# The experts' output bias: from a multiply-add on VectorE to a matmul that opens each sum

### What does this kernel compute?

```python
h = gelu(jnp.einsum('ecd,edf->ecf', xe, W1) + b1[:, None, :], approximate=False)
ye = jnp.einsum('ecf,efd->ecd', h, W2) + b2[:, None, :]
out = ye[idx1, pos1] * (w1 * keep1)[:, None] + ye[idx2, pos2] * (w2 * keep2)[:, None]
```

### What was edited?

The bias b2 is split into three bf16 parts in the first stage (five small operations of VectorE) and written to DRAM by GpSimd. In the expert stage GpSimd clears a tile `b2_rows` (128 partitions x 8 experts x 256, bf16), SyncE loads the three parts into its first three partitions, and each 128-row sum in PSUM opens with a matmul of `ones` by `b2_rows` of its expert. VectorE then only multiplies by the weight, and its register load of the expert's number is gone, as is the 1 MB broadcast load of b2. TensorE and the gathers wait for `b2_rows`. On TensorE the expert number for the up products is now loaded at the top of each slot beside that for the down products, and the numbers kept from slot to slot in the written-out tail (`held`) are gone.

```diff
--- before.py
+++ after.py
@@ -47,6 +47,7 @@
 SLOTS = B // PAIR
 GROUP = 4
 GB = GROUP * PAIR
+BIAS_PARTS = 3
 HALF = HEADS // 2
 QKV = 2 * D + D + 2 * HEADS
 GATE_AT, OUT_AT, BIASES = 2 * D, 2 * D + 2 * HEADS, 2 * D + 2 * HEADS + D
@@ -60,7 +61,7 @@
 ROWS = 2 * TOKENS
 RSQRT_GUESS = float(0x5F3759DF)
 NEWTON_ROUNDS = 3
-FFN_STEPS = 22
+FFN_STEPS = 18
 
 NQK, NV2, NV1, NR2, NCOLS = 0, 2 * PAIR * HEADS, 2 * PAIR * HEADS + PAIR, 2 * PAIR * HEADS + 2 * PAIR, 2 * PAIR * HEADS + 3 * PAIR
 
@@ -160,6 +161,9 @@
         pat_hi = sb("pat_hi", [P, DEPTH, FLATC, P], BF16)
         pat_lo = sb("pat_lo", [P, DEPTH, FLATC, P], BF16)
         tok = sb("tok", [P, 2, D], F32)
+        bias = sb("bias", [P, E * D // P], F32)
+        bias_rest = sb("bias_rest", [P, E * D // P], F32)
+        bias_parts = sb("bias_parts", [P, 3, E * D // P], BF16)
         biases = sb("biases", [P, BIASES], F32)
         bias_high = sb("bias_high", [P, BIASES], BF16)
         bias_mix = sb("bias_mix", [P, BIASES], F32)
@@ -181,6 +185,8 @@
         tok_out = [sem(f"tok_out{i}") for i in range(2)]
         ln_b_ready = sem("ln_b_ready")
         bias_done = sem("bias_done")
+        bias_split = sem("bias_split")
+        bias_out = sem("bias_out")
         zero_ready = sem("zero_ready")
         rows_zero = sem("rows_zero")
         block = ctx.enter_context(nc.Block())
@@ -202,6 +208,7 @@
             load(sp, 1)
             load(sp, 2)
             for dst, src in ((biases[:, OUT_AT:], dram["bo"].partition_broadcast(P)), (w_raw[:], dram["w_qk"]), (ln_w[:], dram["ln_w"]), (ln_b[:], dram["ln_b"]),
+                             (bias[:], dram["biases"]),
                              (g_row[:, 0, :], dram["gq"].partition_broadcast(P)),
                              (g_row[:, 1, :], dram["gk"].partition_broadcast(P))):
                 sp.dma_start(dst, src).then_inc(w_in, 16)
@@ -217,6 +224,7 @@
             sp.wait_ge(zero_ready, 1)
             sp.dma_start(dram["table"].rearrange("(p x r) c -> p x (r c)", p=P, x=4), zeros[:].unsqueeze(1).to_broadcast([P, 4, ZEROS])).then_inc(rows_zero, 16)
             sp.dma_start(dram["out"][TOKENS:TOKENS + P, :], zeros[:, 0:D]).then_inc(rows_zero, 16)
+            sp.wait_ge(bias_out, 48)
             sp.wait_ge(rows_zero, 32)
             sp.wait_ge(tok_out[0], 16 * ((LOADS + 1) // 2))
             sp.wait_ge(tok_out[1], 16 * (LOADS // 2))
@@ -224,6 +232,9 @@
         @block.gpsimd
         def _(pool):
             nc.gpsimd.memset(zeros[:], 0.0).then_inc(zero_ready, 1)
+            for i in range(3):
+                pool.wait_ge(bias_split, 1)
+                pool.dma_start(dram["bias_parts"][i].rearrange("(p c) -> p c", p=P), bias_parts[:, i]).then_inc(bias_out, 16)
 
         def copy_group(act, c):
             act.wait_ge(group_done, c + 1)
@@ -273,9 +284,18 @@
             def by_head(x, kc, i):
                 return x[:, kc, i * D:(i + 1) * D].rearrange("p (h d) -> p h d", d=HD)
 
+            def split_biases():
+                dve.wait_ge(w_in, 16 * 10)
+                dve.wait_ge(consts_in, 16 * 2)
+                for i in range(3):
+                    rest = bias if i == 0 else bias_rest
+                    ins = nc.vector.tensor_copy(bias_parts[:, i], rest[:])
+                    if i < 2:
+                        st.do(ins)
+                        st.do(nc.vector.tensor_tensor(bias_rest[:], rest[:], bias_parts[:, i], ALU.subtract))
+                ins.then_inc(bias_split, 1)
+
             def scale_weights():
-                dve.wait_ge(w_in, 16 * 9)
-                dve.wait_ge(consts_in, 16 * 2)
                 for kc in range(KC):
                     st.mark(nc.vector.tensor_scalar(w_all[:, kc, 0:2 * D], w_raw[:, kc, :], ln_w[:, kc:kc + 1], None, ALU.mult))
                 nc.vector.tensor_copy(ln_b_cols[:], ln_b[:].unsqueeze(2).to_broadcast([P, KC, P])).then_inc(ln_b_ready, 1)
@@ -330,6 +350,7 @@
                     dve.wait_ge(group_done, c - DEPTH + 1)
                 nc.vector.tensor_tensor(chunk(pat_lo, c), chunk(pat, c), chunk(pat_hi, c), ALU.subtract).then_inc(lo_ready, 1)
                 if c == 3:
+                    split_biases()
                     scale_weights()
                 if c in (4, 5):
                     gate_weights(c - 4)
@@ -1067,8 +1088,7 @@
         sb = lambda n, s, d: ctx.enter_context(nc.sbuf_tensor(n, s, d))
         sem = lambda n: ctx.enter_context(nc.semaphore(n))
         pb = lambda n: ctx.enter_context(nc.psum_tensor(n, [P, 512], F32))
-        b2_wide = sb("b2_wide", [P, E, D], F32)
-        begin = sb("begin", [P, 1], F32)
+        b2_rows = sb("b2_rows", [P, E, D], BF16)
         tab = sb("tab", [P, 2, PARTS, 2], F32)
         away = sb("away", [P, PARTS, 2], F32)
         kept = sb("kept", [P, 2, PARTS, 2], F32)
@@ -1085,7 +1105,7 @@
         bH = [pb(f"bH{i}") for i in range(FC // 2)]
         bY = [pb(f"bY{i}") for i in range(2)]
         x_ps = bX[:, :].rearrange("p (c n) -> p c n", c=KC)
-        names = """b2_in begun ids_ready weight_ready gathered0 gathered1 turned xT_hi xT_lo up_done gelu_ready act_ready
+        names = """b2_in b2_zero ids_ready weight_ready gathered0 gathered1 turned xT_hi xT_lo up_done gelu_ready act_ready
             down_done y_ready added dve_steps4 tab_in0 tab_in1""".split()
         q = {n: sem(n) for n in names}
         tab_in = [q["tab_in0"], q["tab_in1"]]
@@ -1119,6 +1139,9 @@
 
         @block.sync
         def _(sp):
+            sp.wait_ge(q["b2_zero"], 1)
+            sp.dma_start(b2_rows[0:BIAS_PARTS].rearrange("p e d -> p (e d)"), dram["bias_parts"]).then_inc(q["b2_in"], 16)
+
             def slot(s, k, ok):
                 if ok(0, TILES):
                     if late(s, 2):
@@ -1126,22 +1149,18 @@
                     n = row_parts(s)
                     start = info(sp, 1, s, E * ROWS - P * n)
                     sp.dma_start(tab[:, k % 2, 0:n], dram["table"][bass.ds(start, P * n), :].rearrange("(h p) c -> p h c", p=P)).then_inc(tab_in[k % 2], 16)
-                if isinstance(s, int) and s == 2:
-                    sp.wait_ge(gathered[0], 16 * PARTS)
-                    sp.wait_ge(gathered[1], 16 * PARTS)
-                    sp.dma_start(b2_wide[:].rearrange("p e d -> p (e d)"), dram["biases"].rearrange("p c -> (p c)").partition_broadcast(P)).then_inc(q["b2_in"], 16)
 
             run(sp, None, slot)
             sp.wait_ge(q["added"], 16 * parts_before(TILES))
 
         @block.gpsimd
         def _(pool):
-            nc.gpsimd.memset(begin[:], 0.0).then_inc(q["begun"], 1)
+            nc.gpsimd.memset(b2_rows[:], 0.0).then_inc(q["b2_zero"], 1)
 
             def add(d, k, h):
 
                 before = [(q["added"], 16 * (parts_before(d) + h))] if h or late(d, 1) else []
-                wait_before_dma(pool, (q["begun"], 1), *([] if h else [(q["y_ready"], d + 1)]), *before)
+                wait_before_dma(pool, (q["b2_in"], 16), *([] if h else [(q["y_ready"], d + 1)]), *before)
                 nc.gpsimd.indirect_dma_start(dram["out"], bass.IndirectOffsetOnAxis(ap=to_id[:, k % 2, h:h + 1], axis=0),
                                              y[:, k % 2, h], None, compute_op=ALU.add).then_inc(q["added"], 16)
 
@@ -1149,7 +1168,7 @@
                 d = s - DOWN
                 if ok(0, TILES):
 
-                    wait_before_dma(pool, (q["begun"], 1), (q["ids_ready"], s + 1), *([(q["turned"], s - 1)] if late(s, 2) else []))
+                    wait_before_dma(pool, (q["b2_in"], 16), (q["ids_ready"], s + 1), *([(q["turned"], s - 1)] if late(s, 2) else []))
                     for h in range(row_parts(s)):
                         nc.gpsimd.indirect_dma_start(x[:, k % 2, h], None, dram["xln"], bass.IndirectOffsetOnAxis(ap=from_id[:, k % 2, h:h + 1], axis=0)
                                                      ).then_inc(gathered[k % 2], 16)
@@ -1161,17 +1180,14 @@
 
         @block.tensor
         def _(pe):
-            held = {}
-
-            def expert(t):
-
-                return held[t] if isinstance(t, int) and t in held else info(pe, 0, t, E - 1)
+            pe.wait_ge(q["b2_in"], 16)
 
             def slot(s, k, ok):
                 u, d = s - UP, s - DOWN
                 if ok(DOWN, TILES):
-                    e_down = expert(d)
+                    e_down = info(pe, 0, d, E - 1)
                 if ok(UP, TILES):
+                    e_up = info(pe, 0, u, E - 1)
                     pe.wait_ge(gathered[(k - UP) % 2], gathers(u, k - UP))
                     if late(u, 1):
                         pe.wait_ge(q["xT_lo"], u)
@@ -1186,21 +1202,16 @@
                     for h in range(row_parts(d)):
                         rows = slice(h * P, (h + 1) * P)
                         out = bY[at][:, h * D:(h + 1) * D]
-                        if h == row_parts(d) - 1 and isinstance(u, int) and FULL <= u + 1 < TILES:
-                            held[u + 1] = info(pe, 0, u + 1, E - 1)
```

(17 more changed lines are left out.)

### What does the profiler show before the change?

The page is one execution under the profiler, slowest core; times in us unless marked ns, Lnnn a source line. Parts: engine busy times, 40 slices in busy tenths (PEclk is TensorE's granted clock), DMA queues, the critical chain, the costliest instruction groups (busy, mean ns, idle before and its releaser), DMA issues.

```text
span 1282.3 us, 37827 instructions
## 1 busy us (share of the span) xinstructions
PE 1167.4 (91%) x12336; PEld 973.3 (76%) x12337; DVE 878.5 (69%) x2881; ACT 582.5 (45%) x1185; POOL 440.6 (34%) x354
## 2 busy tenths in 40 slices
PE   6579999999999999992099999999999999999885
PEld 5357888888788888871088888888888888888764
DVE  6768888888888888865356655566656555666553
ACT  4156666666666666650043333333333333333332
POOL 0000006060505060515524444444444444444432
PEclk9679999999999999995599999999999999999998
DMA  8312333342423343111122333323332333223221
GB/s 273 109 54 81 88 88 90 90 92 89 85 90 90 89 87 104 41 41 21 25 55 47 49 49 49 45 41 49 49 49 45 49 49 45 45 46 49 43 34 23
DMA packets 78650, 84.66 MB, mean 66 GB/s; under 512 B 25841, under 2 KB 68785, under 8 KB 78417
## 3 DMA queue, kind: packets, MB, share of 16 engines
q1 hardware_dynamic: 51712, 52.83, 15.0%
q0 software_dynamic: 25024, 28.79, 14.5%
q10 hardware_dynamic: 1808, 1.64, 0.4%
HBM read 52.76 MB, written 30.37 MB: 65 GB/s over the span
## 4 chain that ended last, share of the span: by engine, by line
PE 40%; DMA 4%; issue 3%; DVE 2%; POOL 1%; ACT 1%; POOLq 0%; ACTq 0%; SPq 0%; DVEq 0%
PE bY L1196 20%; PE bH L1213 18%; DMA out_rows<-y,to_id 2%; PE bX L1180 2%; DMA x<-xln_rows,from_id 1%; DVE act_hi L1283 1%; ACT act_f L1236 1%; DVE y L1295 1%; DVE act_lo L1284 0%; POOL out_rows L1145 0%; POOL x L1154 0%; DMA tab<-table_rows 0%; POOLq L1066 0%; DVE xT L1277 0%; SPq L1108 0%
## 5 line engine op out<-in xcount | busy, mean ns | idle before, releaser
L1236 ACT ACTIVATE act_f<-bH,b 128x256 f32<-128x256 f32 (+1 forms) x472 | 190.6, 454 | 391.2 <-PE bH L1213 381.0
L1213 PE MATMUL bH<-xT,w_ffn_hi 128*128 128x256 bf16 (+1 forms) x1888 | 301.7, 266 | 6.1 <-issue 4.1
L829 POOL DMA_INDIRECT table_rows<-entry,slot_i x128 | 149.9, 1171 | 431.2 <-DVE entry L911 226.4
L1145 POOL DMA_INDIRECT out_rows<-y,to_id x109 | 180.6, 1657 | 292.1 <-DVE y L1295 120.3
L1213 PE MATMUL bH<-xT,w_ffn_lo 128*128 128x256 bf16 (+1 forms) x944 | 249.8, 266 | 0.0
L1196 PE MATMUL bY<-w_ffn_hi,act_hi 128*128 x872 | 238.1, 273 | 4.1 <-DVE act_lo L1284 3.0
L1196 PE MATMUL bY<-w_ffn_lo,act_hi 128*128 x872 | 237.7, 273 | 0.0
L1196 PE MATMUL bY<-w_ffn_hi,act_lo 128*128 x872 | 237.7, 273 | 0.0
L1283 DVE CAST act_hi<-act_f 128x512 bf16<-128x512 f32 (+1 forms) x236 | 95.5, 405 | 186.6 <-ACT act_f L1236 186.4
L1213 PEld LDWEIGHTS bH<-xT,w_ffn_hi 128*128 x1888 | 174.6, 98 | 35.0 <-issue 9.2
L1284 DVE TENSOR_TENSOR act_lo<-act_f,act_hi 128x512 bf16<-128x512 f32 (+1 forms) x236 | 153.8, 652 | 8.1
(11 more groups left out here) (201 smaller groups left out, 2013.3 us busy)
## 6 DMA issues: line engine op xcount, KB each, us to landing
w_stage<-in_w_ffn SPq DMA_DIRECT2D x32, 512.0 KB
out_rows<-h SPq DMA_DIRECT2D x32, 204.0 KB
xln_rows<-x SPq DMA_DIRECT2D x32, 204.0 KB
h<-in_txt SPq DMA_DIRECT2D x32, 154.0 KB
h_again<-in_txt SPq DMA_DIRECT2D x32, 154.0 KB
pat<-in_patches SPq DMA_DIRECT2D x12, 384.0 KB, 5.4
table_rows<-entry,slot_i POOLq DMA_INDIRECT x128
x<-xln_rows,from_id POOLq DMA_INDIRECT x109, 2.8
```

Of the source, the lines that this page charges most:

```text
L829: nc.gpsimd.indirect_dma_start(dram["table"], bass.IndirectOffsetOnAxis(ap=slot_i[0:N, PAIR * first + b, i:i + 1], axis=0), entry[0:N, PAI ...
L1145: nc.gpsimd.indirect_dma_start(dram["out"], bass.IndirectOffsetOnAxis(ap=to_id[:, k % 2, h:h + 1], axis=0), y[:, k % 2, h], None, compute_ ...
L1213: mm = nc.tensor.matmul(bH[b][:, f * TILE:f * TILE + P * row_parts(u)], lhs, xT[:, at, p, kc, 0:P * row_parts(u)], start=i == 0, stop=i == ...
L1236: ins = nc.scalar.activation(act_f[:, 2 * b + f, cols], bH[b][:, f * TILE:f * TILE + P * row_parts(u)], ACT.Gelu, bias=m.b1[:, bass.ds(e * ...
```

### What were the times without the change?

| what | before |
|---|---|
| time, median of 3 runs | 1284.12 us (1282.85 to 1284.2) |
| time of the profiled execution | 1284.2 us |
| span of the profiled execution | 1282.3 us |
| TensorE matmuls busy | 1167.4 us (91%) |
| VectorE busy | 878.5 us (69%) |
| ScalarE busy | 582.5 us (45%) |
| GpSimd busy | 440.6 us (34%) |
| granted TensorE clock, mean | 0.956 of full speed |
| 720 to 1170 us (expert loop): TensorE busy | 448.05 of 450 us, clock 1.00 |
| same stretch: VectorE, ScalarE, GpSimd busy | 273.62, 160.37, 215.42 us |

### What did the forecast say?

TensorE was taken to set the end in the expert stage. The terms 6.4 + 2.5 + 3 + 2 + 0.5 - 4 gave 10.4 us more, taken as 9 us: 1293 us, range 1287 to 1303.

### What happened to the run time?

Run time went up by 0.64%.

The changed kernel takes 1292.02 us (median of 4 runs, 1290.39 to 1293.13) where the kernel before took 1284.16 us in the same series: ratio 1.0064, 95% interval 1.0038 to 1.0092, or 8 us more, within 5 and 12.

What follows compares the result with a forecast made beforehand.

Steps and rivals of the forecast that it cites:

- its doubt about two of them: Whole sum: as both exposures were called uncertain, 9 us more was taken instead of the summed 10.4 us.
- Bias matmuls: Expert stage on TensorE: 109 more matmuls of 0.109 us make 11.9 us; 5.5 us given back, 6.4 us stays.
- an existing hole: Each full tile: TensorE waits for the last act_lo; the first part's bias matmul fills this, about 50 x 0.11 us.
- Two register loads together: Top of each TensorE slot: two loads exposed by some 0.05 us per full tile, 2.5 us; half tiles 3 us.
- VectorE gives back 4 us in the half tiles: Half tiles: VectorE's bias product holds up xT; seven TensorE waits of 0.67 us, 4 us in all, go.
- A later start of the expert stage: Start of expert stage: everything waits for a memset of 2048 bf16 per partition, 2 us with what follows.
- The split of the bias in the first stage: First stage: splitting the bias adds about 0.5 us.

### Why was the prediction right in its sum, and where its terms were off?

The prediction was 1293 us, within 1287 to 1303, slower with a chance of 0.86; the measured time is 1292.02 us against 1284.16. Direction and size came out. Its terms add up to 10.4 us more; it took 9 us, by no row but its doubt about two of them, and 8 us was measured. Below, "half tiles" are the last nine tiles, of 128 rows instead of 256, and the "loop" is the hardware loop over the tiles of 256 rows before them. Times of parts come from one profiled execution of each kernel, and those of the half tiles are uncertain by 1.0 to 1.6 us, as in five of eight executions the granted TensorE clock was 1.2 instead of 2.4 GHz for a few us there.

**The main cause.** The change makes VectorE lighter and TensorE's work longer, and these two are about level; what makes it slower is mostly the two register loads that TensorE now has at the top of each slot. One step after the other, as ratios to the kernel before: with VectorE's part in the bias taken away alone the kernel took 0.9928; with all of the change, but the register loads where they had been and the bias rows off the path at the start, 0.9997; with the start as the change has it too, but still the old places of the register loads, 1.0007; the whole change 1.0064. In time that is 9.2 us less, then 8.9 us, 1.3 us and 7.3 us more. Each of the last three steps is uncertain by 3.5 to 4.4 us, so that the late start alone is not resolved, and the loads cost 7.3 us by the ratios and 6.2 us by the medians (1292.02 - 1285.81). The bias matmuls are about as large a cost as the loads: without them, all else as changed, the kernel took 1.0020, 5.7 us less. They are what the lighter VectorE pays for.

**Bias matmuls: 11.9 us of work, 5.5 given back in an existing hole, 6.4 left.** Right for the full tiles, and a little small for the kernel. TensorE spent 0.109 us on each, and a full tile went from 11.03 to 11.14 us with two of them. Against the kernel with the light VectorE alone, the kernel that also had the matmuls (and the loads and the start as before) took 518.0 - 511.4 = 6.6 us more in the loop for 10.0 us of matmuls, and 7.8 us more in the whole stage. The hole is not closed by the lighter VectorE: with that alone the full tiles stayed at 11.11 and 11.03 us. The Trainium skill, TensorE: Matmul & The Clock Gate, section Back-to-back issue gap, gives N / 2.4 + 2.5 ns as the spacing of single matmuls at full clock, which makes an estimate of 109 ns for 256 columns. The trace agrees with 5.24 us for 48, though each of these has a weight load beside it.

**Two register loads together: 2.5 us in the full tiles, 3 us in the half tiles.** The step was right and was named as uncertain, but its first part was a little large and its second too small, and it is the term that decides. With the loads put back the loop was 1.9 us and the half tiles with the end 5.0 us shorter, up to 1 us of the latter by the clock. In the loop the loss is not the same in each tile, as the prediction had it (0.05 us), but sits in every second slot, the first of each pass of the loop, whose transposes wait some 0.2 us. In the half tiles it is 1.2 us in six slots. The prediction took from one load hidden today that two would be hidden nearly as well. In the loop of the kernel before, the single load began at 890.1 us and the transposes at 891.46 us, a lead of 1.4 us. With two loads, from the first of them to the transposes, it was 898.1 to 899.74 us, 1.6 us: some 0.2 us too long. In a half tile it was 1246.7 to 1248.12 us, 1.4 us, but TensorE had run out of work 0.2 us after the first load began, so 1.2 us of it were idle. Why the lead is so short there no run shows; in the kernel before, no half tile's slot had both loads at its top, so no row gave it.

**VectorE gives back 4 us in the half tiles.** The mechanism was right, the size too small. The prediction summed the seven waits before the up products, 4.1 us. With VectorE's load and product taken out alone, the half tiles and the end were 90.2 - 84.5 = 5.7 us shorter and the kernel 9.2 us faster (6.3 to 12.3); the profile accounts for 7.0 us in the expert stage. The clock hides more: one slot of the half tiles took 8.55 us there, partly at 1.2 GHz, and 6.96 us in the kernel before at 2.4 GHz, 1.6 us more in spite of the lighter VectorE. The rest lies within the interval. A wait row counts only TensorE's idle time before one group. The chain behind it, down to the scatter of the last tile, moves as well: from the last tile's transposes to the end it was 22.7 us before and 21.1 us with the light VectorE.

**The two terms are not independent.** The loads at the top, put alone into the kernel before, made the same six waits of 7.3 us in all, but cost nothing in the half tiles (88.9 against 90.2 us, both at 2.4 GHz), since VectorE's chain had been holding TensorE up there anyway. That kernel lost 3.5 us (0.6 to 6.2); its profile has 3.8 us more in the loop, and 1.6 us more at the start that the edit does not explain, as the first load of the table took 3.45 instead of 1.9 us in that execution. With the light VectorE the same loads cost 5.0 us in the half tiles. The prediction added a gain and a loss that use the same idle time, as if each stood alone. By the traces the gain was 1.7 us and the loss 1.4 us larger than forecast. That these cancel in the sum was luck.

**A later start of the expert stage: 2 us.** Right: from the first memset of the stage to the first transpose 8.21 us became 10.42 us, and it was 8.21 us again with the bias rows off the path and the loads put back. In whole kernels this part was not resolved: taking it away gave 0.2 us with the loads at the top and 1.4 us with the loads put back.

**The split of the bias in the first stage: 0.5 us.** Not seen. The first statistics of the attention stage began at 46.83, 45.90 and 45.53 us in the three kernels without the split and between 45.35 and 47.10 us in the five with it; the means are 46.1 us in both. After the five operations of 0.17 us VectorE still waits for ScalarE and DMA before the next stage (1.65 us and 2.80 us in the changed kernel), which would hide them.

### What carries over to other kernels?

A matmul more on a TensorE that sets the time costs its spacing, less what a hole of the same tile takes in; look for the hole first. Count a sequencer's register loads like work: one that is hidden says nothing about two in a row, and what must be compared is the time from the load to the first instruction that it holds up, in each kind of slot, above all in slots of short instructions. And where a change takes away one wait and adds another in the same slots, run each alone: both may fall on the same idle time.

### What did the runs show of the hardware?

A register load from SBUF took 0.30 us on TensorE's sequencer, with 0.15 us and more of register work behind it. Two of them at the top of a slot left TensorE idle for 1.2 us where the slots were short, and for some 0.2 us in every second slot of the loop. The Trainium skill, DMA: Bandwidth & Descriptors, section Latency and other measured facts, gives a floor of about 600 ns for a `tensor_load`; the trace has half of that for the instruction and about 0.6 us only with its register work, and the measurement decides.

Zeroing 2048 bf16 per partition took GpSimd 1.80 us and VectorE 0.91 us, where the latter's instruction is written as 1024 uint32. The Trainium skill, VectorE: DVE Perf Modes, section Zero memsets can be issued as uint32 (trn2), says that a memset takes one cycle per element whatever the type, so that a memset of zero over 2-byte elements pays to be issued as uint32, with half the elements. The row of 128x1024 uint32 agrees in form; that it halves VectorE's time no run here shows, as none has the same zeroing in bf16 on VectorE; the row of 128x2048 bf16 is GpSimd's.

In the half tiles, 48 up products of 128 columns took 4.11 us (from 1263.33 to 1267.44 us in the kernel before), 0.086 us each, against 0.109 us for 256 columns: half the columns, but four fifths of the time.

The granted TensorE clock fell from 2.4 to 1.2 GHz in five of eight executions at the same place, in or just behind a wait of 2.4 to 2.6 us for gathered rows at the start of the half tiles; with waits of 1.68 and 1.70 us there it did not, and in one execution it did not with 2.51 us either. The slot behind it took 8.50 to 8.82 us in four of the five, 7.41 us in the fifth, and 6.96 to 7.74 us in the three that stayed at 2.4 GHz.
